# Edge one-hots of a two-layer graph network: counts taken from the sign of the weighted sums, one-hots built against an iota in PSUM, edge groups moved one projection later, and fewer warm-up matmuls

### What does this kernel compute?

```python
edge_index = jnp.stack([src, dst])
xn = _layernorm(x, axis=-1)
x = x + _L0_gnn_ref(xn, edge_index, ...) + _L0_mix_ref(xn[None], ...)[0]   # the table of connected pairs
x = x + _L0_ffn_ref(_layernorm(x, axis=-1)[None], ...)[0]
xn = _layernorm(x, axis=-1)
x = x + _L1_gnn_ref(xn, edge_weight, edge_index_t, ...) + _L1_mix_ref(xn[None], ...)[0]
x = x + _L1_ffn_ref(_layernorm(x, axis=-1)[None], ...)[0]

# in _L1_gnn_ref
m = jnp.maximum(jnp.max(weighting_gate), jnp.float32(0.0))
exp_e = jnp.exp(weighting_gate - m)
row_sum = jax.ops.segment_sum(exp_e, src, num_segments=n_nodes)
atten_e = exp_e / (row_sum[src] + 1e-06)
out0 = jax.ops.segment_sum(atten_e[:, None] * Mfeat[dst], src, num_segments=n_nodes)
out1 = jax.ops.segment_sum(atten_e[:, None] * Mfeat[src], dst, num_segments=n_nodes)
```

### What was edited?

The counts of groups 0 to 4 are no longer multiplied: their left 256 columns hold the sums of the high parts and the right 256 those of the low parts, in one matmul of 512 columns, and a pair counts as connected where its sum of high parts is above 0 (high parts are held at 2^-120 or more). Groups 6, 7 and 5 put their counts in a bank of their own. VectorE compares four edges' rows at a time with an iota that ScalarE has copied to a PSUM bank, which is out of the rotation until it has been used; ScalarE makes the weighted rows from these by scaling. Each edge group stands one projection later, 14 warm-up matmuls stand where 24 were, and GpSimd takes mix_p's low parts after the wait for the count one-hots.

```diff
-PLAIN_ORDER = [4, 6, 7, 5]
+PLAIN_ORDER = [6, 7, 5]
 SCALED_ORDER = [6, 7, 5]
-WEIGHTED_BY_VECTOR = [0, 1, 3, 4]
-WEIGHTED_BY_SCALAR = [0, 2]
-SQUARED = {(0, 1): 0, (1, 1): 1, (2, 1): 2, (2, 0): 3, (3, 1): 4, (3, 0): 5}
+SOURCES_BY_VECTOR = [1, 2, 3, 4]
 FC = 4 * D // P
 K0, K1 = 3, 4
+SMALLEST = 2.0 ** -120
...
+        + by_half("mix.num") + ["cnt.late"] + both("mix.oT") + ["cntT"] + both("mix_p", "adj")
...
+IOTA_BANK, FIRST_ON_ALL = ROTATING - 1, JOBS.index("mix.kv.0")
+
+
+def turns():
+
+    first = FIRST_ON_ALL % (ROTATING - 1)
+    order = [i % (ROTATING - 1) for i in range(FIRST_ON_ALL)]
+    later = [b % (ROTATING - 1) for b in range(first, first + ROTATING - 1)] + [IOTA_BANK]
+    order += [later[i % ROTATING] for i in range(len(JOBS) - FIRST_ON_ALL)]
+    jobs, order = ["iota"] + JOBS, [IOTA_BANK] + order
+    return {job: (order[:i].count(b), b) for i, (job, b) in enumerate(zip(jobs, order))}
+
+
+TURN = turns()
...
-LOW_ON_VECTOR = [4 * WEIGHTS.index(w) + c for w, cs in (("mix_v", (1, 3)), ("mix_q", (1, 3)), ("ffn_q", (2, 3)),
+LOW_ON_VECTOR = [4 * WEIGHTS.index(w) + c for w, cs in (("mix_v", (1, 3)), ("mix_k", (3,)), ("mix_q", (1, 3)), ("ffn_q", (2, 3)),
...
+            hot5 = counting.enter_context(nc.sbuf_tensor("hot5", [P, EG, 4, N], BF16))
...
+        dst16 = sb("dst16", [P, 2, EG, N], BF16)
+        edge_f = sb("edge_f", [P, 2, EC])
...
             def edge_group(g):
 
-                if g in PLAIN_ORDER:
-                    pe.wait_ge(hots_plain, PLAIN_ORDER.index(g) + 1)
+                if g in SOURCES_BY_VECTOR:
+                    pe.wait_ge(hots_src_by_vector, SOURCES_BY_VECTOR.index(g) + 1)
                 else:
-                    if (g, 0) not in SQUARED:
-                        pe.wait_ge(hots_src, EG * (g + 1))
-                    pe.wait_ge(hots_squared, max(SQUARED.get((g, kind), 0) for kind in range(2)) + 1)
-                if g in WEIGHTED_BY_SCALAR:
-                    pe.wait_ge(hots_copied, WEIGHTED_BY_SCALAR.index(g) + 1)
-                if g in WEIGHTED_BY_VECTOR:
-                    pe.wait_ge(hots_weighted, WEIGHTED_BY_VECTOR.index(g) + 1)
+                    pe.wait_ge(hots_src, EG * (g + 1))
+                pe.wait_ge(hots_weighted, g + 1)
                 h, _ = hots(g)
                 for c in range(EG):
                     for t in range(NT):
-                        src = h[:, c, 0, token(t)]
-                        mm(acc[t][:, :], src, h[:, c, 1:3, :], start=g == c == 0, stop=False, skip_group_check=True)
-                        last = mm(acc[t][:, N:], src, h[:, c, 3, :], start=False, stop=False, skip_group_check=True)
+                        last = mm(acc[t][:, :], h[:, c, 0, token(t)], h[:, c, 2:4, :], start=g == c == 0, stop=False,
+                                  skip_group_check=True)
                 last.then_inc(hots_used, 1)
 
-            def edge_counts(g):
-
-                pe.wait_ge(hots_plain, PLAIN_ORDER.index(g) + 1)
-                h, _ = hots(g)
-                for c in range(EG):
-                    for t in range(NT):
-                        last = mm(acc[t][:, 0:N], h[:, c, 0, token(t)], h[:, c, 1, :], start=False,
-                                  stop=g == PLAIN_ORDER[-1] and c == EG - 1, skip_group_check=True)
-                if g == PLAIN_ORDER[-1]:
-                    last.then_inc(counts_full, 1)
+            def late_counts():
+
+                ps = take("cnt.late")
+                for g in PLAIN_ORDER:
+                    pe.wait_ge(hots_plain, PLAIN_ORDER.index(g) + 1)
+                    h, _ = hots(g)
+                    for c in range(EG):
+                        for t in range(NT):
+                            last = mm(ps[:, t * N:(t + 1) * N], h[:, c, 0, token(t)], h[:, c, 1, :],
+                                      start=g == PLAIN_ORDER[0] and c == t == 0,
+                                      stop=g == PLAIN_ORDER[-1] and c == EG - 1, skip_group_check=True)
+                last.then_inc(full_of("cnt.late"), 1)
...
-            keep_warm(24)
+            keep_warm(14)
             to_features("xT0", XN, LN_IN0)
             for t in range(NT):
                 high_out(pe, f"xT0.{t}")
             for _ in both_tiles("mix_v", XT):
                 for t in range(NT):
                     stored(pe, f"xT0.{t}")
+            for t in range(NT):
+                per_token("mix_k", XT, t)
             edge_group(0)
-            for t in range(NT):
-                per_token("mix_k", XT, t)
+            for j in range(2):
+                per_feature("mix_q", XT, j)
             edge_group(1)
-            for j in range(2):
-                per_feature("mix_q", XT, j)
+            for t in range(NT):
+                per_token("gnn", XT, t)
             edge_group(2)
-            for t in range(NT):
-                per_token("gnn", XT, t)
-            edge_group(3)
             pe.wait_ge(consts, ALL_CONSTS)
             for t in range(NT):
                 stored(pe, f"mix_v.{t}")
             linear_sums("mix", kphi_m, 0)
+            edge_group(3)
+            linear_products("mix", qphi_m, 0)
             edge_group(4)
-            linear_products("mix", qphi_m, 0)
-            for g in PLAIN_ORDER[1:]:
-                edge_counts(g)
+            late_counts()
             heads_to_features("mix")
...
-            def weighted_hots(g, cs=range(EG)):
+            def equal(out, kind, g):
+
+                counted = bank("iota")[:, 0:N].unsqueeze(1).broadcast_to([P, EG, N])
+                ends = edge_f[:, kind, g * EG:(g + 1) * EG].unsqueeze(2).broadcast_to([P, EG, N])
+                return v.tensor_tensor(out, counted, ends, ALU.is_equal)
+
+            def source_hots(g):
 
                 hots_free(dve, g)
-                h, _ = hots(g)
-                for c in cs:
-                    e = g * EG + c
-                    for i in range(2):
-                        last = v.tensor_scalar(h[:, c, 2 + i, :], iota16[:, :], edge_f[:, 1, e:e + 1],
-                                               ewr[:, i, e:e + 1].bitcast(F32), ALU.is_equal, ALU.mult)
-                last.then_inc(hots_weighted, 1)
+                equal(hots(g)[0][:, :, 0, :], 0, g).then_inc(hots_src_by_vector, 1)
+                if g == SOURCES_BY_VECTOR[-1]:
+                    dve.wait_ge(hots_src_by_vector, len(SOURCES_BY_VECTOR))
+                    dve.wait_ge(hots_dst, DEFERRED)
+                    v.tensor_copy(gmax[:, 3:4], gmax[:, 2:3]).then_inc(read_of("iota"), 1)
+
+            def target_hots(g):
+
+                if g >= 2:
+                    dve.wait_ge(hots_weighted, g - 1)
+                equal(dst16[:, g % 2, :, :], 1, g).then_inc(hots_dst, 1)
...
-            v.tensor_copy(edge_f[:, 0:2, :], edge_i[:, :, :])
-            v.tensor_scalar(edge_f[:, 2:4, :], edge_i[:, :, :], -1.0, None, ALU.mult).then_inc(dst_ready, 1)
+            v.tensor_copy(edge_f[:, :, :], edge_i[:, :, :]).then_inc(dst_ready, 1)
             dve.wait_ge(dst_ready, 1)
+            filled(dve, "iota")
+            target_hots(0)
...
-            link(v.tensor_copy(ewr[:, 0, :], ew[:, 1, :]))
+            link(v.tensor_scalar(ewr[:, 0, :], ew[:, 1, :], SMALLEST, None, ALU.max))
...
-            weighted_hots(0, range(2))
             for t in range(NT):
                 turned_low("xT0", XT, t)
             weight_low("mix_v")
+            target_hots(1)
+            weight_low("mix_k")
+            source_hots(1)
...
+            target_hots(2)
...
-            weighted_hots(3)
+            source_hots(2)
+            target_hots(3)
...
-            plain_hots(4)
+            source_hots(3)
+            target_hots(4)
             for j in range(2):
                 elu_out(2 + j, qphi_m[:, 2 * j:2 * j + 2, :].rearrange("p c n -> p (c n)"))
-            weighted_hots(4)
+            plain_hots(6)
+            source_hots(4)
...
-            dve.wait_ge(counts_full, 1)
-            for t in range(NT):
-                last = v.tensor_scalar(cnt[:, t, :], acc[t][:, 0:N], 1.0, None, ALU.min)
+            filled(dve, "cnt.late")
+            v.tensor_scalar(cnt.rearrange("p t n -> p (t n)"), bank("cnt.late")[:, :], 1.0, None, ALU.min)\
+                .then_inc(read_of("cnt.late"), 1)
+            stored(dve, "cnt.late")
+            for t in range(NT):
+                last = v.scalar_tensor_tensor(cnt[:, t, :], acc[t][:, 0:N], 0.0, cnt[:, t, :], ALU.is_gt, ALU.max)
             last.then_inc(acc_read, 1)
...
-            dve.wait_ge(row_sum, 1)
+            dve.wait_ge(late_sums, 1)
+            for t in range(NT):
+                last = v.tensor_tensor(att[:, t, :], acc[t][:, 0:N], att[:, t, :], ALU.add)
+            link(last)
+            link(v.tensor_reduce(rowsum[:, :], att[:, :, :], AX.X, ALU.add))
...
-            def squared_hots(g, kind):
-
-                u = SQUARED[g, kind]
-                if u >= 2:
-                    act.wait_ge(hots_squared, u - 1)
+            def weighted_hots(g):
+
```

(95 more changed lines are left out.)

### What did one profiled run look like?

One profiled execution on the slowest core, in us unless ns is written; L12 is line 12 of the kernel. 1 busy time (PEld: TensorE's weight loads), 2 busy tenths in 40 slices (PEclk: granted clock), 3 DMA queues, 4 the chain that ended last, 5 costly groups with the idle time before them and its releaser, 6 DMA issues. The chain is left out here.

```text
span 356.8 us, 6546 instructions
## 1 busy us (share of the span) xinstructions
PE 329.6 (92%) x2263; PEld 280.3 (79%) x2263; DVE 237.5 (67%) x451; ACT 200.2 (56%) x464; POOL 202.6 (57%) x177
## 2 busy tenths in 40 slices
PE   8999998988989699988879889999999989899996
PEld 8889896677866498976669667886899757799884
DVE  3999989644678731377598586428247697899800
ACT  4999539735897133246146797168454792566300
POOL 4899366114899250304316799468375991759910
PEclk9999999999999999999989999999999999999999
DMA  7970140009965450000008975416412462131000
GB/s 238 347 244 7 42 145 2 0 25 268 392 230 175 93 109 10 0 2 0 0 6 259 351 261 198 142 44 211 130 39 103 177 220 87 70 108 60 2 29 29
DMA packets 24402, 43.31 MB, mean 121 GB/s; under 512 B 3634, under 2 KB 3634, under 8 KB 24370
## 3 DMA queue, kind: packets, MB, share of 16 engines
q1 hardware_dynamic: 24082, 42.85, 36.9%
q10 hardware_dynamic: 288, 0.05, 0.1%
HBM read 42.37 MB, written 0.52 MB: 120 GB/s over the span
## 5 line engine op out<-in xcount | busy, mean ns | idle before, releaser
L1982 POOL TENSOR_TENSOR wl<-wraw,wh 128x512 fp32r<-128x512 f32 x124 | 168.3, 1357 | 63.5 <-ACT wh L1677 54.2
L1677 ACT CAST wh<-wraw 128x512 fp32r<-128x512 f32 (+1 forms) x136 | 78.8, 624 | 19.2 <-DMA wraw<-in_ffn_w 5.4
L564 PE MATMUL bank<-XT,wh 128*128 128x256 f32 x208 | 51.9, 287 | 1.7 <-POOL wl L1982 1.3
L564 PE MATMUL bank<-XT,wl 128*128 128x256 f32 x208 | 51.0, 283 | 0.0
L564 PEld LDWEIGHTS bank<-XT,wh 128*128 128x128 f32 x208 | 39.7, 191 | 3.5 <-issue 2.3
L564 PEld LDWEIGHTS bank<-XT,wl 128*128 128x128 f32 x208 | 39.8, 191 | 0.0
L1972 POOL TENSOR_TENSOR rstd<-ve,half 128x1 f32<-128x1 f32 x14 | 8.5, 606 | 49.0 <-DVE ve L1141 49.0
L1753 ACT ACTIVATE PR<-bank,nmax 128x256 f32<-128x256 f32 (+1 forms) x64 | 29.3, 471 | 6.8 <-DVE nmax L1300 3.7
L571 PE MATMUL bank<-XT,wh 128*128 128x256 f32 x208 | 28.7, 283 | 0.0
L1307 DVE COPY PT<-bank 128x512 f32<-128x512 f32 (+1 forms) x32 | 19.9, 649 | 13.0 <-PE bank L860 13.0
L571 PEld LDWEIGHTS bank<-XT,wh 128*128 128x128 f32 x208 | 26.6, 191 | 0.0
(11 more groups left out here) (304 smaller groups left out, 753.2 us busy)
## 6 DMA issues: line engine op xcount, KB each, us to landing
wraw<-in_weights SPq DMA_DIRECT2D x88, 256.0 KB, 3.6
wraw<-in_sp_w SPq DMA_DIRECT2D x22, 256.0 KB, 4.3
wraw<-in_ffn_w SPq DMA_DIRECT2D x20, 256.0 KB, 5.7
wraw<-in_tm_w SPq DMA_DIRECT2D x16, 256.0 KB, 7.2
rslot<-in_rows SPq DMA_DIRECT2D x9, 256.0 KB, 6.1
X<-in_x SPq DMA_DIRECT2D x2, 256.0 KB, 3.2
router_w<-in_routers SPq DMA_DIRECT2D x1, 512.0 KB
out<-ZN SPq DMA_DIRECT2D x2, 256.0 KB, 2.1
```

Source lines behind the costliest of these rows:

```text
L564: mm(ps[:, f * N:(f + 1) * N], part[:, token(2 * (j % 2) + f)], src[0][:, c, :], start=begin, stop=False, skip_group_check=True)
L1677: s.copy(parts(k)[0], raw(k, choice)).then_inc(high_done, 1)
L1982: g.tensor_tensor(lo, raw(k, choice), hi.bitcast(F32), ALU.subtract).then_inc(low_done[0], 1)
```

### What were the times without the change?

| what | value |
|---|---|
| median of three runs | 362.0 us |
| profiled execution, its own time | 358.56 us |
| span of its trace | 356.8 us |
| busy share of the span | PE 92%, VectorE 67%, GpSimd 57%, ScalarE 56% |
| granted TensorE clock, mean of the span | 0.995 |
| from 15 to 40 us: PE busy in each stretch of 5 us | 5.00 of 5.00 |
| from 15 to 40 us: VectorE and ScalarE busy in each stretch of 5 us | 4.55 to 4.93, and 3.86 to 4.97 |
| from 55 to 60 us: PE busy | 3.93 of 5.00 |

### What was expected?

TensorE, gapless from 15 to 40 us, was the bound: 4.8 us of matmuls plus 2 us of lead-in gave 6.8 us, 4.5 to 5 left at the graph product; from the 362.0 us median it forecast 356.5 us, range 350.5 to 360.5.

### What happened to the run time?

The edit saved 1.2% of the run time.

The changed kernel takes 353.72 us (median of four runs, 353.46 to 355.16); four runs of the kernel before have a median of 359.81 us. The ratio is 0.9881, with a 95% interval of 0.9842 to 0.9919: 2.9 to 5.7 us less, 4.3 us in the middle. The two medians alone lie 6.1 us apart, but two of the four runs before took 362 us and two 357 us, so the text goes by the ratio. The forecast was 356.5 us, from a median of 362.0 us; its range, 350.5 to 360.5 us, holds the time, and the change is within 2%.

What follows compares the result with a forecast made beforehand.

Steps and rivals of the forecast that it cites:

- TensorE was the limit and 0.12 us the right price: Edge groups, 15 to 40 us: TensorE busy without a gap; 40 dropped low-part matmuls at 0.12 us save 4.8 us.
- VectorE and ScalarE would not become the limit: Same stretch: VectorE swaps some forty narrow compares for nine wide ones, ScalarE loses its squares; neither should set the pace.
- 2 us from the shorter lead-in: Lead-in: fourteen warm-ups take 3.6 us, ending before the second layernorm tile at 9.76; all behind starts about 2 us earlier.
- GpSimd's row would hold the graph product until about 60 us: Before the graph product: GpSimd's wait ends near 47.5, then low parts, biases, degrees and scaling; 4.5 to 5 us remain.
- 6.8 us of TensorE's matmuls and lead-in: At the linear attention: 4.8 us from dropped matmuls and about 2 us from the lead-in, together 6.8 us earlier.
- one set moved: Count one-hots: one of three sets built earlier, which with 6.8 us saved moves the wait's end from 55.56 to near 47.5.
- All later stages move up by as much: After the graph product: router, loads and all later stages move up by its 4.5 to 5 us, none made shorter.

### Why was the prediction right, and where it was wrong?

**The main cause.** The 4.3 us come from the 40 narrow TensorE matmuls (256 columns, the low parts of the first five edge groups) that the change drops. With a 256-column matmul put back behind each of the 40 wide ones, and all else of the change kept, the kernel took 358.57 us beside 358.48 us for the kernel before on the same chip, a ratio of 0.9994 (0.9963 to 1.0025), where the changed kernel has 0.9881 (0.9842 to 0.9919).

**TensorE was the limit and 0.12 us the right price: right.** The forecast read the price from the distance of two starts in the old stream and took 40 of them, 4.8 us. An edge group went from 2.78 to 1.85 us, 4.65 us for five. TensorE's rows show no gap from 11.87 to 52.0 us in the changed kernel. A row's own duration, 0.27 us for the narrow matmul, would have promised more than twice that. The forecast also said that VectorE and ScalarE had to lose work for this stretch to shorten; no run drops the matmuls and leaves those two as full as they were, so that is not shown.

**VectorE and ScalarE would not become the limit: right.** In that stretch TensorE waited for neither. VectorE's wide compares, four edges by 256 columns from PSUM, took 1.21 to 1.23 us each. Run beside GpSimd's low parts they took no longer.

**2 us from the shorter lead-in: wrong; the profile of the changed kernel shows none of it.** The forecast let 14 warm-ups end before the second normalised tile is ready, took the old 9.76 us for that moment, and so had all that follows start 2 us earlier. But the change itself puts GpSimd's first low part where two compares had stood: it ran from 8.89 to 10.15 us, before from 11.59 us, and VectorE's second normalised tile beside it took 1.59 us instead of 0.55 and ended at 10.44 us. TensorE, its warm-ups done at about 8.5 us, was busy 0.91 us of the three from 9 to 12 us, and its granted clock fell to 0.50 until 15 us: mix_v's first six matmuls took 2.90 us instead of 1.62. What followed mix_v began at 18.92 us, before the change at 18.94.

Two runs bear on the links. With GpSimd's low part held back until the tile was written, and 14 warm-ups, the tile took 0.55 us, the clock stayed at 1.00, the graph product came 1.47 us earlier and the kernel took 352.05 us, a ratio of 0.9810 (0.9773 to 0.9847). With 24 warm-ups again the tile was stretched (1.59 us), the clock stayed at 1.00 and nothing was lost (354.26 us, product 0.33 us earlier).

The loss is not the same in every execution. Two more profiles have the changed kernel's lead-in and its stretched tile, that with the narrow matmuls put back and that with mix_p's low parts taken early. In the first the 14 warm-ups took 4.33 us, TensorE then waited 0.60 us for the tile, the clock held, and what follows mix_v began at 17.75 us. In the other they took 3.57 us, TensorE waited 1.27 us, the clock fell as in the changed kernel (3.29 us and 1.38 us), and it began at 19.30 us. So the lead-in gave anything from a loss of 0.4 us to a gain of 1.2 us, and in these profiles the stretched tile cost the clock only where the warm-ups also ended early.

The Trainium skill, page "SBUF — State Buffer", section "SBUF: two separate sides", says that GpSimd and VectorE, the latter in a two-port mode or with two SBUF inputs, share a pair of ports as an exclusive lock for a whole instruction, which whichever starts first gets. The trace fits a lock rather than a share: GpSimd's instruction took 1.26 us, no longer than in the kernel before (1.28 us), and the tile of 0.55 us ended 0.29 us behind it. It does not show that the first to start gets the pair, for VectorE's row begins 0.04 us ahead of GpSimd's; and no run shows in which mode the tile ran.

**GpSimd's row would hold the graph product until about 60 us: right, but by luck in one term.** The forecast let the last count one-hots be ready at 47.5 us and put GpSimd's low parts, biases, degrees and the scaling behind them. The row began at 47.54 us and the product at 60.02 us, 1.13 us after TensorE could have started it. With mix_p's low parts taken ahead of that wait, the wait was gone and the product came at 59.26 us. But the forecast made up the 8.0 us by which the one-hots came earlier (55.42 to 47.40 us at their end) from 6.8 us of TensorE's matmuls and lead-in and the rest from one set moved. The linear sums, whose results VectorE copies before it builds these one-hots, came 5.74 us earlier (46.85 to 41.11): three lighter groups, 3 x 0.93 = 2.8 us, and group 3, 2.78 us, which now stands behind them. The copies ended 5.4 us earlier, and the other 2.6 us are the set of one-hots that is now built before them (it started 2.62 us ahead of the next set, 49.60 to 52.22). The forecast did not count the moved group and counted a lead-in that gave nothing here; the two nearly cancelled, and that 47.5 us was met so closely is luck.

**All later stages move up by as much: not quite, in the profiles.** The product was 4.42 us earlier, the span 3.4 us shorter. Up to the turned features of the third layernorm 3.90 us were left (122.67 to 118.77), and 6 us later 2.36 us (127.42 to 125.06): there the granted clock was 0.72 from 122 to 126 us, with the same work at 1.00 before. The waits ahead of it are the same in both traces (1.56 and 0.77 us; 1.54 and 0.77). All five profiles of the changed kernel and its variants show such a dip between 116 and 128 us, the one profile of the kernel before shows none (all six show another one between 175 and 190 us). That does not make it the change's doing: that profile has a mean granted clock of 0.995, and of the 13 later runs of the kernel before only two have that, the other eleven 0.984 to 0.990, against 0.984 to 0.990 in the four runs of the changed kernel. So most runs of the kernel before have more time at the low clock than its profile shows; where in the run it lay is not on record, and what sets it off was not tested. About 1 us came back in the following attention (206.19 to 202.90 us at its first scores).

**The level.** The forecast subtracted 5.5 us from a median of 362.0 us that three runs gave; a later 13 runs of the kernel before had a median of 358.48 us. The terms of the forecast add up to a product 4.4 us earlier (64.44 to 60.03), the text said 4.5 to 5 us, and 5.5 us were subtracted; 4.42 us were measured at the product and 4.3 us by the ratio. The absolute time was forecast 2.8 us too high; the level of the old kernel, 3.5 us lower in the later runs than the forecast took it, is more than enough for that.

### What carries over to other kernels?

Where one engine runs without a gap, price what you take from it by the distance of starts in its stream; relief on the other engines was worth nothing by itself here. Before you shorten a warm-up, look at what the same change lets run beside the work that the first real matmul waits for: a GpSimd instruction that came 2.7 us earlier (11.59 to 8.89 us) stretched that work, and the gap on TensorE was followed by half clock in two of three profiles. When a step is moved across a sum that others wait for, count the step itself as part of what they gain. And before you put a difference far behind the change down to it, compare the granted clock of all runs and not of the two profiles alone.

### What did the runs show of the hardware?

- A VectorE instruction with one SBUF tile of 128x512 as input and output (tensor_scalar) took 0.55 us alone and 1.59 to 1.60 us beside a GpSimd subtraction of two SBUF tiles that began within 0.05 us of it, in all four kernels that have this order; in the kernel before, with a one-input GpSimd compare starting 0.06 us after it, it took 0.55 us.
- Wide VectorE compares with an iota in PSUM, 128x1024, took 1.21 to 1.23 us, with GpSimd's low parts beside them or not; compares of 128x256 bf16 with an iota in SBUF, eight of them, took 1.66 us alone and 2.57 to 2.70 us with low parts beside them for a part of that time.
- TensorE's granted clock fell to 0.50, the lower of the two levels (1.2 GHz), without any single wait longer than 1.38 us in the lead-in. The Trainium skill, page "TensorE: Matmul & The Clock Gate", section "What's actually happening", names the same two levels. In the run with the matmuls put back, where TensorE was busy without a gap from 8 to 10 us and 0.90 us of the next two, it held at 1.00.
- The same warm-ups do not take the same time: 28 instructions took 3.29 us in one profile and 4.33 us in another, with a granted clock of 1.00 in both.
